# Norms, router, experts, second attention and low-rank part in quarters of 256 tokens instead of halves of 512

### Which function is being tuned?

```python
def _layernorm(x, axis=-1, eps=1e-05): ...
# L0 attention: 16 heads of 8, keys and values from ctx_1024 (2 x 77 x 128)
scores = jnp.einsum('bhqd,bhkd->bhqk', q, k) / jnp.sqrt(jnp.float32(D))
x = jnp.einsum('bhqk,bhkd->bhqd', jax.nn.softmax(scores, axis=-1), v)   # then @ Wo.T
# L0 experts: all 8 are computed for every token, DFF = 512, the best two count
topk_vals, topk_idx = jax.lax.top_k(probs, TOPK)
gate = jnp.einsum('btk,btke->bte', router_weights, one_hot)
h = jax.nn.silu(jnp.einsum('btd,efd->btef', x, W1))
out = jnp.einsum('bte,bted->btd', gate, jnp.einsum('btef,edf->bted', h, W2))
# L1 attention: 4 heads of 32, one key/value head, rms norms, rotary positions, key mask
logits = jnp.einsum('BTKGH,BSKH->BKGTS', q, k)
probs = jax.nn.softmax(jnp.where(mem_mask[:, None, None, None, :], logits, MASK_FILL), axis=-1)
# L1 low-rank part: a dense product, and the best of 4 pairs of ranks 1, 2, 4, 8, gated
base = jnp.einsum('bcd,od->bco', x, W)
return base + jnp.sum(ret[..., None] * l, axis=2)
# whole
x = x + _L0_xattn_ref(_layernorm(x), ...)
x = x + _L0_ffn_ref(_layernorm(x), ...)
x = x + _L1_xattn_ref(_layernorm(x), ...)
x = x + _L1_ffn_ref(_layernorm(x), ...)
```

### What was edited?

The tokens of everything after the first attention's scores are taken in four quarters of 256 (two tiles). A unit is now a pair of hidden blocks of one expert for one quarter: six up products of 256 columns and four down products; there are still 64. Three PSUM banks instead of two hold expert outputs. Norms, residuals, the reciprocal of the first attention and the second attention have one call for each quarter, and the router takes two tiles, two tiles and four tiles. The six exponentials of a batch in the first attention have six buffers instead of four. The first up products stand ahead of the last two value groups of batch 1 and of the router. Between the units of quarter m stand the second attention of quarter m-1 and the low-rank part of quarter m-2. Behind the last unit stand the second attention of quarter 3, the low-rank part of quarters 2 and 3, and fewer products that only keep TensorE busy. The two rotary products become one, the key blocks of the second attention move to GpSimd, and the store goes out in four parts. `normalise1`, `project`, `match`, `choose_one` and the others of these parts are the functions of before with two tiles instead of four. Old lines are shown where they are short; the order of before is in the kernel above.

```diff
...
+NQ, TQ = 4, 2
+SQ = TQ * P
...
-UB = E * FC
+NY = 3
+PAIRS = FC // 2
+UQ = E * PAIRS
+UNITS = NQ * UQ
...
-        PTs = sb("PTs", [P, 4, 2, S]); PT = PTs[0:BK, :, :, :]
+        PTs = sb("PTs", [P, UH, 2, S]); PT = PTs[0:BK, :, :, :]
...
-        A1, B1, C1B, D1 = 4, 5, 6, 7
-        NAT1 = (D1, A1, B1, C1B)
+        TURN1 = (4, 5, 6, 7)
+        OUT0 = (5, 5, 6, 7)
+        TURN2 = (6, 6, 6, 0)
+        QK = (7, 7, 7, 1)
+        NAT1 = ((6, 7), (6, 7), (6, 7), (2, 3))
+        PV1 = (6, 6, 6, 0)
+        OUT1 = (7, 7, 7, 1)
+        TURN3 = (5, 5, 5, 2)
+        PD = (5, 5, 5, 3)
+        GD = (5, 5, 5, 6)
+        LAST = (5, 5, 5, 4)
+        ROUTES = (slice(0, 2), slice(2, 4), slice(4, 8))
...
+            def normalise(q):
+                dve.wait_ge(pv_ok, NB * (q // 2 + 1))
+                if q >= 2:
+                    dve.wait_ge(proj_ps, q - 1)
+                half = slice(q % 2 * SQ, (q % 2 + 1) * SQ)
+                link(nc.vector.reciprocal(rsum[:, half], PS[:, 7, half]))
+                nc.vector.tensor_tensor(OnT[:, half], PS[:, 6, half], rsum[:, half], ALU.mult).then_inc(ont_ok, 1)
...
             max_parts(1)
...
             normalise(0)
...
+            normalise(1)
+            first_residual(0)
             norm_stats(1, 0)
...
             norm_apply(1, 0)
...
+            first_residual(1)
+            z_low(0)
+            norm_stats(1, 1)
...
+            norm_apply(1, 1)
+            logits_copy(0)
             choose(0, 0)
             choose(0, 1)
...
+            normalise(2)
             weigh(0)
             gated(0)
...
+            normalise(3)
             gated(1)
...
+            for m in range(2, NQ):
+                p, r = m - 1, m - 2
+                gated(E * m - 1)
+                norm_stats(2, p)
+                residual1(r)
+                norm_apply(2, p)
+                norm_stats(3, r)
+                gated(E * m)
+                norm_apply(3, r)
+                rotate(p)
+                gated(E * m + 1)
+                q1_low(p)
+                project(r)
+                gated(E * m + 2)
+                subtract_max(p, 0)
+                subtract_max(p, 1)
+                gated(E * m + 3)
+                match(r)
+                margins(r)
+                gated(E * m + 4)
+                choose_one(r)
+                gated(E * m + 5)
+                gated(E * m + 6)
+                finish(r)
+                if p < 2:
+                    normalise1(p)
+            gated(E * NQ - 1)
+            norm_stats(2, 3)
+            norm_apply(2, 3)
+            normalise1(2)
+            rotate(3)
+            residual1(2)
+            q1_low(3)
+            norm_stats(3, 2)
+            subtract_max(3, 0)
+            norm_apply(3, 2)
+            subtract_max(3, 1)
+            project(2)
+            match(2)
+            margins(2)
+            choose_one(2)
+            normalise1(3)
+            residual1(3)
+            norm_stats(3, 3)
+            finish(2)
+            norm_apply(3, 3)
+            project(3)
+            match(3)
+            margins(3)
+            choose_one(3)
+            finish(3)
...
             max_rows(1)
...
+            idle_turns(5, 0)
+            scores(1, 0)
+            scores(1, 1)
+            out_proj(0)
+            scores(1, 2)
+            scores(1, 3)
             values(1, 0)
             scores(1, 4)
...
+            transposes(1, 0)
+            out_proj(1)
             scores(1, 5)
...
             def up(u):
...
+                q, e, pair = u // UQ, u % UQ // PAIRS, u % PAIRS
+                if u == 0:
+                    pe.wait_ge(exp_ok, 2 * UH - 1)
+                if pair == 0 and q == 0:
                     pe.wait_ge(w_up, e + 1)
...
+                if u % UQ == 0:
+                    pe.wait_ge(z_hi[q], 1)
                 if u >= 2:
                     pe.wait_ge(silu_ok, u - 1)
...
+                for i in range(2):
+                    c = 2 * pair + i
+                    hi, lo = W1hi[:, e, c * P:(c + 1) * P], W1lo[:, e, c * P:(c + 1) * P]
+                    to = PS[:, u % 2, i * SQ:(i + 1) * SQ]
+                    nc.tensor.matmul(to, hi, Zhi[:, columns_of(q)], start=(i == 0), stop=False)
+                    nc.tensor.matmul(to, lo, Zhi[:, columns_of(q)], start=False, stop=False)
+                    if u % UQ == 0 and i == 0:
+                        pe.wait_ge(zsplit_ok[q], 1)
+                    last = nc.tensor.matmul(to, hi, Zlo[:, columns_of(q)], start=False, stop=(i == 1))
+                last.then_inc(h_ps, 1)
             def down(u):
...
+                n, e, pair = u // PAIRS, u % UQ // PAIRS, u % PAIRS
                 pe.wait_ge(silu_ok, u + 1)
...
+                if pair == 0 and n >= NY:
+                    pe.wait_ge(y_used, n - NY + 1)
+                for i in range(2):
+                    for t in range(TQ):
+                        last = nc.tensor.matmul(PS[:, 2 + n % NY, t * P:(t + 1) * P], H[:, u % NH, i * SQ + t * P:i * SQ + (t + 1) * P], W2s[:, e, 2 * pair + i, :],
+                                                start=(pair == 0 and i == 0 and t == 0), stop=(pair == PAIRS - 1 and i == 1 and t == TQ - 1))
                 last.then_inc(down_ok, 1)
...
+            up(0)
+            up(1)
+            values(1, 1)
+            router(0)
+            values(1, 2)
+            up(2)
+            up(3)
             pe.wait_ge(exp_ok, 2 * UH)
...
             pe.wait_ge(ld_down, 32)
...
+            for u in range(UNITS):
+                m, k = u // UQ, u % UQ
                 down(u)
...
+                if u + LAG < UNITS:
                     up(u + LAG)
...
+                if m == 0:
+                    if k == 5:
+                        transposes(1, 1)
+                    if k == 7:
+                        router(1)
+                    if k == 9:
+                        out_proj(2)
+                        out_proj(3)
+                    if k == 10:
+                        pe.wait_ge(lg_read, 2)
+                        turned_context()
+                    if k == 12:
+                        context_keys()
+                    if k == 14:
+                        transposes(1, 2)
+                    if k == 15:
+                        transposes(1, 3)
+                if m == 1 and k == 1:
+                    pe.wait_ge(kv1_read, 1)
+                    router(2)
+                if m >= 1:
+                    if k == 2:
+                        transposes(2, m - 1)
+                    if k == 4:
+                        q1_proj(m - 1)
+                    if k == 7:
+                        nat1(m - 1)
+                    if k == 12 and m < 3 or k == 13 and m == 3:
+                        turn(m - 1, 0)
+                        turn(m - 1, 1)
+                    if k == 14 and m < 3:
+                        values1(m - 1)
+                if m >= 2:
+                    if k == 0:
+                        out1_proj(m - 2)
+                    if k == 3:
+                        transposes(3, m - 2)
+                    if k == 5:
+                        projections(m - 2)
+                    if k == 11:
+                        gated_down_rows(m - 2)
+                    if k == 13:
+                        last_product(m - 2)
+            values1(2)
+            pe.wait_ge(y_used, NQ * E - 2)
+            keep_clock(8)
+            transposes(2, 3)
+            keep_clock(2)
+            q1_proj(3)
+            out1_proj(2)
+            keep_clock(8)
+            nat1(3)
+            keep_clock(2)
+            transposes(3, 2)
+            keep_clock(2)
+            projections(2)
+            turn(3, 0)
+            keep_clock(2)
+            turn(3, 1)
+            values1(3)
+            keep_clock(4)
+            gated_down_rows(2)
+            keep_clock(4)
+            out1_proj(3)
+            last_product(2)
+            keep_clock(10)
+            transposes(3, 3)
+            keep_clock(2)
+            projections(3)
+            base_product(3)
+            gated_down_rows(3)
+            last_product(3)
...
```

More of the change, by code:

```diff
@@ L188, in _ @@
                 sp.dma_start(Wst[:, e - NST, :], up_w[e]).then_inc(ld_up[e - NST], 16)
[L189 to L192, removed]
+            for q in range(NQ):
+                sp.wait_ge(x_ok[q], 3)
+                sp.dma_start(out_d[:, quarter(q), :], X[:, quarter(q), :]).then_inc(stored, 16)
+            sp.wait_ge(stored, 16 * NQ)
         @block.gpsimd
@@ L241, in _ @@
                 split_weights(e)
+            inverse_root(1, 0)
+            pool.wait_ge(z_ok[0], 1)
+            split_weights(4)
+            inverse_root(1, 1)
+            for e in range(5, E):
+                split_weights(e)
             pool.wait_ge(c_ss, 1)
@@ L248, in _ @@
             pool.wait_ge(sim_rn, 1)
[L249 to L259, removed]
+            inverse_root(1, 2)
+            inverse_root(1, 3)
+            pool.wait_ge(kv1_read, 1)
```

(237 more changed lines are left out.)

683 lines of the change are left out of this document (289 added, 394 removed).

### What did one profiled run look like?

How to read it: one execution, slowest core, us unless ns; L and a number is a source line. 1 busy time by engine, 2 the same in 40 slices (tenths; PEclk the granted TensorE clock), 3 DMA queues, 4 the chain that set the end, 5 groups by cost and what they waited for, 6 DMA issues and landing times.

```text
span 246.5 us, 3318 instructions
## 1 busy us (share of the span) xinstructions
PE 221.5 (90%) x1283; PEld 168.1 (68%) x1283; DVE 118.3 (48%) x352; ACT 84.3 (34%) x132; POOL 43.3 (18%) x44
## 2 busy tenths in 40 slices
PE   7599988669399999999999999999899969977994
PEld 5337643223148999999999887996699745736782
DVE  3387755584129830692115355210863744545171
ACT  2525544261134334333333331683225011410000
POOL 2216794002790100000001000000010700000120
PEclk9959999957858999999999999999999999995899
DMA  6991023000000000000000000000000010000001
GB/s 180 392 414 61 1 75 97 0 0 3 0 0 0 4 0 0 3 0 1 3 0 0 3 0 0 3 0 0 3 0 1 4 39 5 0 0 3 0 0 43
DMA packets 4954, 8.24 MB, mean 33 GB/s; under 512 B 381, under 2 KB 3146, under 8 KB 4682
## 3 DMA queue, kind: packets, MB, share of 16 engines
q1 hardware_dynamic: 4362, 7.32, 8.4%
q10 hardware_dynamic: 576, 0.71, 1.0%
HBM read 7.50 MB, written 0.52 MB: 33 GB/s over the span
## 4 chain that ended last, share of the span: by engine, by line
PE 64%; DVE 7%; ACT 1%; issue 0%
PE PS L1022 23%; PE PS L1094 7%; PE PS L1011 6%; PE PS L1013 6%; PE PS L1012 6%; DVE PTs L676 3%; PE PS L1057 2%; PE PS L1029 2%; PE PS L890 1%; PE PS L1050 1%; PE PS L801 1%; PE PS L1064 1%; PE PS L1044 1%; PE PS L904 1%; PE PS L1040 1%; PE PS L1089 1%
## 5 line engine op out<-in xcount | busy, mean ns | idle before, releaser
L1022 PEld LDWEIGHTS PS<-W2s,H 128*128 128x128 f32 x512 | 65.4, 191 | 6.8 <-ACT H L343 1.7
L1022 PE MATMUL PS<-W2s,H 128*128 128x128 f32 x512 | 67.6, 276 | 0.0
L343 ACT ACTIVATE H<-PS 128x512 f32<-128x512 f32 x64 | 38.1, 597 | 73.3 <-PE PS L1013 73.3
L204 POOL TENSOR_TENSOR rstd<-ve,mhalf 128x4 f32<-128x4 f32 x8 | 8.1, 1010 | 147.5 <-DVE ve L438 147.4
L651 DVE SCALAR_TENSOR_TENSOR X<-PS,gate,X 128x128 f32<-128x128 f32 x64 | 18.0, 344 | 30.5 <-PE PS L1022 30.4
L1011 PE MATMUL PS<-Zhi,W1hi 128*128 128x512 f32 x64 | 31.0, 484 | 0.0
L1094 PE MATMUL PS<-W1hi,identr 128*128 128x512 f32 x98 | 28.5, 434 | 0.0
L1013 PE MATMUL PS<-Zlo,W1hi 128*128 128x512 f32 x64 | 25.7, 401 | 0.0
L1012 PE MATMUL PS<-Zhi,W1lo 128*128 128x512 f32 x64 | 25.7, 401 | 0.0
L1094 PEld LDWEIGHTS PS<-W1hi,identr 128*128 128x128 f32 x98 | 19.0, 205 | 5.1 <-issue 1.5
L306 ACT ACTIVATE PTs<-PS 103x1024 f32<-103x1024 f32 x12 | 12.0, 1021 | 14.7 <-PE PS L875 14.4
(11 more groups left out here) (164 smaller groups left out, 275.7 us busy)
## 6 DMA issues: line engine op xcount, KB each, us to landing
Wst<-up SPq DMA_DIRECT2D x8, 256.0 KB, 5.6
W2s<-down SPq DMA_DIRECT2D x2, 1024.0 KB, 11.5
C1s<-c SPq DMA_DIRECT2D x1, 749.0 KB, 7.7
W1s<-w SPq DMA_DIRECT2D x1, 572.5 KB, 8.9
X<-x SPq DMA_DIRECT2D x2, 256.0 KB, 4.9
out<-X SPq DMA_DIRECT2D x2, 256.0 KB, 2.3
C0s<-c ACTq DMA_DIRECT2D x1, 356.0 KB, 6.6
ctx<-ctx SPq DMA_DIRECT2D x1, 308.0 KB, 6.6
```

The source lines that it names most:

```text
L343: nc.scalar.activation(H[:, u % NH, :], PS[:, u % 2, :], ACT.Silu).then_inc(silu_ok, 1)
L1022: last = nc.tensor.matmul(PS[:, 2 + n % 2, t * P:(t + 1) * P], H[:, u % NH, t * P:(t + 1) * P], W2s[:, e, c, :], start=(c == 0 and t == 0) ...
```

### How long did it take before?

| | us |
|---|---|
| three runs | 245.83, 248.49, 250.78; median 248.49 |
| the profiled execution, its time | 248.28 |
| the profiled execution, its span | 246.5 |
| TensorE busy (products) | 221.5, 90% of the span |
| VectorE busy | 118.3, 48% |
| ScalarE busy | 84.3, 34% |
| GpSimd busy | 43.3, 18% |

### What happened to the run time?

The kernel now needs 7.6% less time.

The kernel after takes 228.37 us (median of 228.03 to 228.89) where the kernel before takes 249.2 us (four runs beside it): a ratio of 0.9242, 95% interval [0.915, 0.9333]. The ratio leaves out runs that lie more than 1.5% above the fastest of their kernel, here 249.92 and 250.78 us of the kernel before. The span of the profiled execution goes from 246.5 to 227.1 us.

The account below looks back on a forecast made before the run. TensorE was taken to bound the kernel once the expert stream runs, 64 units making about 102 us. The sum was 248.5 - 12 + 5 - 20 + 5 - 3.4 + 4 = about 227 us, range 215 to 239.

Parts of the forecast that it names:

- first up product earlier: Entry of the expert stream: the first up product starts near 61 us instead of 73.06, 12 us earlier.
- value groups and router moved into the stream: Entry: about 5 us of value and router work moves from ahead of the expert stream into it.
- other TensorE work moved into the stream: Expert stream: it takes over about 5 us of TensorE work from the stretch behind it.
- the wait for the reciprocal in the stream goes: Expert stream: the chain's wait for a reciprocal at 173.21 us disappears, 3.4 us and more.
- new stalls: Expert stream: shorter quarters give VectorE less slack to route, normalise and gate in order, adding 4 us.
- 256-column products: Expert stream: a 256-column product was assumed to cost half a 512-column one, so no term was added.
- stretch behind the stream: From 193.86 us to the span's end: 52.6 us shrink to 32, 20 less, with little beyond the last quarter left.
- The stream keeps its pace with 256-column products: Expert stream: 64 units of the same work, one every 1.59 us, still make about 102 us.
- The entry waits for four tiles, the values and the router: Before the stream: these hold the first up product until 73.06 us; afterwards two tiles and a half reciprocal suffice.
- The first up products gain by standing ahead of the values: Entry: standing before the last two value groups is part of the estimated 12 us earlier start; no separate size.
- VectorE gates late with shorter quarters, 4 us: Expert stream: VectorE, with less slack, must route, normalise and gate in order; 4 us of stalls added.
- The third quarter's work fills waits of the last one: Behind the stream: the third quarter's VectorE work fills some waits there; part of the 32 us estimate, no separate size.

### Why was the prediction right, and which of its terms were not?

The forecast was 227 us by a shorter entry and a shorter end around an unchanged expert stream; 228.4 us was measured. The main cause of the gain is the size of the last piece: the stretch from the last gating to the end fell from 52.6 to 34.4 us, 18.2 us, where the two spans differ by 19.4. Not all of that is gained, as about 6.5 us of TensorE work went from there into the stream; 11.7 us are left. The entry gives nearly as much: the first up product came 15.0 us earlier, 10.8 us less the work moved from there. New stalls and a slower pace of the stream took 3.2 us back (2.8 + 1.2 - 0.8). That the end goes with the size of its piece is shown by the kernel before with its last piece cut to two tiles and fewer clock-keeping products: its stretch is 33.4 us (228.62 us in all). That kernel leaves out the second attention and the low-rank part of the last 256 tokens. Cutting keeping products alone gave 5.2 us in the median (243.55 against 248.73) and 3.0 us of the stretch in its profile (49.6 us), and halving the piece, with the keepers cut to fit, another 14.9 us (16.2 of the stretch). So 3 to 5 us could have been had at the end without quarters.

By the terms of the sum, predicted and measured:

| term | predicted us | measured us |
|---|---|---|
| first up product earlier | -12 | -15.0 |
| value groups and router moved into the stream | +5 | +4.2 |
| other TensorE work moved into the stream | +5 | +6.5 |
| the wait for the reciprocal in the stream goes | -3.4 | -0.8 |
| new stalls | +4 | +2.8 |
| 256-column products | 0 | +1.2 |
| stretch behind the stream | -20 | -18.2 |

The 6.5 us are what is left of the stream's 13.9 us once the other rows of the stream are taken off, so they hold whatever else changed there: in the kernel before, the first up products took 0.43 us each at a granted clock of 0.50, later ones 0.23 us. The 1.2 us are 64 units times 0.02 us.

- *The stream keeps its pace with 256-column products.* Right, but for 1.2 us put at nothing: a unit recurs every 1.605 us, 1.59 before.
- *The entry waits for four tiles, the values and the router.* The direction was right, the size short by 3 us, and a cause was missed: for 5.4 us the norm's inverse root waited for GpSimd, whose queue had two small roots and a weight split ahead of it (input ready at 58.91, begun at 64.34). For want of it TensorE stood still for 3.75 us, until 66.56, and its granted clock was 0.50 from 66 to 76 us; the forecast's 3.57 us for a value group were read there, and the group takes 1.85 us at 1.00 after the change. With nothing but this root moved ahead, the kernel before took 245.69 us against 248.73, and by the traces, from the variance to the last gating, 1.7 us less. After the change the root begins 0.2 us behind its input. Of the 15.0 us, 5.4 arose by the end of the variance (53.56 against 58.91); from there to the first up product 4.3 us pass, 14.0 before, and 8.5 with only the root moved. Less the values and the router that it passes, the earlier start is worth 10.8 us (15.0 - 4.2).
- *The first up products gain by standing ahead of the values.* Of no value: with values and router put back ahead of them, the stretch from the first exponential of the second batch to the last gating took 140.71 us, and 141.48 with the products first. TensorE work that is moved is not saved.
- *The stream loses the reciprocal's 3.4 us and more.* Wrong: the chain led through the reciprocal, but TensorE lost only 0.8 us, since it still had products. A row of the chain says who came last, not how long the engine in question stood still.
- *VectorE gates late with shorter quarters, 4 us.* The size was near, the cause wrong: no wait in the stream is for gating. TensorE waits 2.6 us for ScalarE and 0.2 us for the first split. In the kernel after ScalarE changes its function table for the exponential of the second attention and back again, between two Silu:

```profile
114.67 0.60 ACT L398 ACTIVATE H<-PS 128x512 f32<-128x512 f32 x1 [0.92 <-PE PS L1181]
...
115.28 1.28 ACT L415 ACT_TABLE_LOAD   x1
...
116.58 0.72 ACT L415 ACTIVATE Pn<-Pn 128x616 f32<-128x616 f32 x1
...
117.31 1.28 ACT L398 ACT_TABLE_LOAD   x1
...
118.61 1.08 ACT L398 ACTIVATE H<-PS 128x512 f32<-128x512 f32 x2
...
119.35 0.36 PE L1177 MATMUL PS<-Zhi,W1hi 128*128 128x256 f32 x1 [0.61 <-ACT H L398]
```

  The Silu stops for 3.3 us; the units that TensorE has in hand cover all but 0.6 us. In all, 1.7 of the 2.6 us are waits behind such changes. (The Trainium skill, "ScalarE: Activation LUTs", section "What ACT_TABLE_LOAD costs", gives 1283 ns for the load, as here, and a drain of 1380 ns beside it; no such gap stands ahead of either load in these rows, and the measurement decides.)
- *The third quarter's work fills waits of the last one.* In part: with the third quarter's work behind the stream left out from the normalisation of its second attention on, the stretch is 4.1 us shorter. It costs, among other things, because VectorE stands in order: the third quarter's choice waits for GpSimd's power (1.65 us, from 207.19), and the last quarter's reciprocal, whose input is ready at about 207.5, begins at 209.84.

What stays open: how far the clock-keeping products that remain behind the stream pay for themselves was not tried, what the shorter reciprocal and norms alone give at the entry was not tried either, and the split of the 6.5 us by part was not measured.

### What carries over to other kernels?

When a chain of dependent stages follows a dense stream, its length goes with the size of the last piece: cut the pieces so that only a small one is left at the end, and let the others follow each other inside the stream. Before crediting such a cut, read what else stands in the chain: overlong filler products (3 to 5 us here) and a small operation that queues behind big ones on another engine (1.7 us here, by the traces) can be had without it. Count work that only moves into the stream with its full price, and take a wait from the engine's own waits, not from the length of the row that released it.

### What did the runs show of the hardware that was not expected?

The granted clock of TensorE differed between executions with the same instructions up to that point: from 37 to 50 us it was 0.50 (1.2 GHz) in the profile of the kernel after and 1.00 (2.4 GHz) in one with values first, and the exponentials behind it began at 51.20 and 47.81 us, 3.4 us apart (the two need not have been on one chip). TensorE had stood still for about 1.5 us ahead of it in both (to 35.46 and 36.35). Of one kernel on one chip, runs with a mean clock of 0.968 took 228.3 and 228.5 us, one with 0.977 took 225.56. (The Trainium skill, "TensorE: Matmul & The Clock Gate", Part 1, calls the number of products at the lower clock at a kernel's start "run-variable"; in these traces the stretch at the lower clock, though in mid-kernel, varied too, from 13 us to none.) Two variants that differ by 3 us in their medians are to be compared from a common event in the traces, behind such a stretch.
